# Routing a second layer's experts by groups of four batches inside its attention

### What is the reference?

```python
x = x + jnp.tanh(g_xattn[0]) * _L0_xattn_ref(_layernorm(x), ctx_1024, ctx_1024, ...)   # 16 heads of 8
x = x + jnp.tanh(g_ffn[0]) * _L0_ffn_ref(_layernorm(x), ...)                           # shared + 2 of 8 experts
x = x + jnp.tanh(g_xattn[1]) * _L1_xattn_ref(_layernorm(x), ctx_1024, ctx_1024, ...)   # 16 heads of 64
x = x + jnp.tanh(g_ffn[1]) * _L1_ffn_ref(_layernorm(x), ...)                           # below

# _L1_ffn_ref
logits = jnp.einsum('bsd,ed->bse', x, gate_w) + gate_b
scores = jax.nn.softmax(logits, axis=-1)
topk_scores, topk_idx = jax.lax.top_k(scores, 2)
dispatch = jnp.einsum('bsk,bske->bse', topk_scores, jax.nn.one_hot(topk_idx, 8))
for i in range(8):
    wi = w_flat[:, i:i + 1]
    h = jax.nn.relu(jnp.einsum('nd,hd->nh', x_flat * wi, w1[i]) + b1[i])
    y = jnp.einsum('nh,dh->nd', h, w2[i]) + b2[i]
    out = jnp.where(wi > 0, y, out)
```

### Which lines change?

The second attention and the second experts' phase become one block, `second_layer_phase`. Routing goes by groups of four batches: when a group has left the attention, its rows are normalised, transposed, given logits, picked, ranked, weighted and scattered while later batches are in the attention; the last group follows the attention. So that a row's slot is known before all rows are counted, each expert gets a region of 16 tiles (`REGION`) in DRAM, with 8 tiles beyond, 136 in all in place of 23. All 136 are written with zeros, in eight shares, from the queue of SP in the first attention's loop; the padding rows of the second layer go. A row number of zero stands for "none". When all are counted, a plan gives for each of 23 tiles its expert and its place, and SP loads the tile from that place. The constants of the routing are loaded at the end of the first attention, ahead of the second attention's weights. The expert buffers are put into the key and value buffers, the loops over tiles are unrolled, and the experts' phase that is left serves the first layer alone.

```diff
+REGION = B * S // 128
+NO_ROW = 65536.0
 # first_attention_phase, SP
             def experts_share(e):
                 sp.dma_start(k.wup[:, e, :], w['up0'][:, e]).then_inc(k.w_in[0], 16)
...
+                n = REGION + 1
+                part = slice(n * e, n * e + n) if isinstance(e, int) else bass.ds(n * e, n)
+                sp.dma_start(k.slots[1][part].rearrange('t s c -> s t c'), rows(k.zero_row[:, :], n)).then_inc(k.zeros_in_slots, 16)
+            sp.wait_ge(zero_row_set, 1)
             with sp.Fori(1, PAIRS) as i:
...
             experts_share(0)
...
+            for dst, src in [(k.router[:, :], w['router1']), (k.gate_b[:, :], w['gate_b4']), ...]:   # ten loads
+                sp.dma_start(dst, src).then_inc(k.route_in, 16)
             for dst, src in [(k.wk1[:, :], w['wk1']), ...]:
                 sp.dma_start(dst, src).then_inc(k.att1_in, 16)
 # second_layer_phase, PE
+            def turn_rows(g):
+                pe.wait_ge(rows_ready, GB * g + GB)
...
+                for s in range(GB):
+                    mm = nc.tensor.transpose(rows_ps[g][:, s, :], k.rowbuf[:, GB * g + s, 0:D], k.ident[:, :])
+                mm.then_inc(turned, 1)
+            def logits(g):
...
+                for s in range(GB):
+                    nc.tensor.matmul(lg_ps[g][:, E * s:E * s + E], xT[:, s, :], k.router[:, :], start=True, stop=False)
+                    mm = nc.tensor.matmul(lg_ps[g][:, E * s:E * s + E], ones_row[:, :], k.gate_b[:, E * s:E * s + E],
+                                          start=False, stop=True)
+            def ranks(g):
...
+                nc.tensor.matmul(rank_ps[g], k.before16[:, :], u, start=True, stop=False)
+                for back in range(1, GB + 1):
+                    mm = nc.tensor.matmul(rank_ps[g][:, back * E:], k.ones16[:, :], u[:, 0:(GB + 1 - back) * E],
+                                          start=False, stop=(back == GB))
             def step(b):
+                g = b // GB - 1
                 turn_probs(b, 0)
                 if b:
                     values(b - 1, 1)
+                if b % GB == 0 and b >= 2 * GB:
+                    ranks(g - 1)
+                if b % GB == 2 and g >= 0:
+                    turn_rows(g)
...
                 turn_probs(b, 1)
+                if b % GB == 2 and g >= 0:
+                    logits(g)
 # POOL
+                if stage == 0 and g >= 0:
+                    deviations(GROUPS + g)
+                if stage < 2 and g >= 1:
+                    for s in range(2 * stage, 2 * stage + 2):
+                        scatter(GB * (g - 1) + s)
 # DVE: 23 short operations for each group, between those of the attention; after the last group
+            plan(V.tensor_tensor(counts[:, :], run[:, :], k.region[:, :], ALU.subtract))
...
+            V.tensor_tensor(place[:, :], tile_at[:, :], k.iota_tile[:, :], ALU.add).then_inc(plan_ready, 1)
 # SP
+            for tile in range(NT):
+                at = sp.value_load(place[0:1, tile:tile + 1], min_val=0, max_val=E * REGION + E - 1)
+                if tile == 0:
+                    sp.wait_ge(scattered, 16 * B)
+                if tile >= R:
+                    sp.wait_ge(tile_out[tile % R], 16 * (tile // R))
+                sp.dma_start(xin[tile % R], slots_dram[at]).then_inc(tile_in[tile % R], 16)
 # first_experts_phase
+        nc.clear_and_free_semaphores(earlier_used)
```

More of the change, by code:

```diff
@@ L603, in second_attention_phase @@
     W1 = 8
+    NT = NTILES[1]
+    OPS = 23
+    tg = k.tg[:, 3:4]
+    slots_dram, out_dram = k.slots[1], k.outs[1]
     with ExitStack() as ctx:
-        t = Tools(nc, ctx, "att1", k.used)
+        t = Tools(nc, ctx, "lay1", k.used)
         xn = [t.sb(f"xn{i}", [128, D]) for i in range(2)]
@@ L617, in second_attention_phase @@
         centre = t.sb("centre", [128, B])
+        xT = t.sb("xT", [128, GB, S])
+        lg_sb, rank_sb = t.sb("lg", [128, GB, E]), t.sb("rank", [128, GB + 1, E])
+        pr, key, onehot, rest, at_slot = (t.sb(n, [128, GB, E]) for n in ("pr", "key", "onehot", "rest", "at_slot"))
+        uses = t.sb("uses", [128, GB + 1, E], BF16)
+        top, allp, i1, m2, i2, chosen = (t.sb(n, [128, GB]) for n in ("top", "allp", "i1", "m2", "i2", "chosen"))
+        weight = t.sb("weight", [128, B])
+        slot = t.sb("slot", [128, B], I32)
+        ones_row = t.sb("ones_row", [1, 128])
+        run = t.sb("run", [128, E])
+        counts, tiles, spare, ends = (t.sb(n, [128, E]) for n in ("counts", "tiles", "spare", "ends"))
+        over, upto_tiles = t.sb("over", [128, E, B]), t.sb("upto_tiles", [128, E, E])
+        past, past_spare = t.sb("past", [128, NT, E]), t.sb("past_spare", [128, NT, E])
+        tile_e, tile_at = t.sb("tile_e", [128, NT]), t.sb("tile_at", [128, NT])
+        expert, place, put_row = (t.sb(n, [128, NT], I32) for n in ("expert", "place", "put_row"))
+        ROW = ROWS[1]
+        xin = [k.kv_sb[r // 4][:, ROW * (r % 4):ROW * (r % 4) + ROW] for r in range(R)]
+        upw = [k.kv_sb[2][:, F * i:F * i + F] for i in range(4)]
+        y = [k.kv_sb[3][:, D * r:D * r + D] for r in range(R)]
+        hT = [k.kv_sb[3][:, 1024 + 512 * i:1024 + 512 * i + 512].rearrange("p (c s) -> p c s", c=FC) for i in range(2)]
+        upb = [t.sb(f"upb{i}", [128, FC]) for i in range(4)]
+        xt, yb = xn, xnT
         sc_ps = [[t.ps(f"sc_ps{hf}{r}", [128, G, S]) for r in range(2)] for hf in range(2)]
@@ L779, in _, with expert_turn, expert_up, expert_down @@
             values(B - 1, 1)
+            ranks(GROUPS - 2)
             project_out(B - 1)
+            turn_rows(GROUPS - 1)
+            logits(GROUPS - 1)
+            ranks(GROUPS - 1)
+            def expert_turn(tile):
+                pe.wait_ge(tile_in[tile % R], 16 * (tile // R + 1))
+                if tile:
+                    pe.wait_ge(xt_ready, tile)
+                nc.tensor.transpose(tr_ps, xin[tile % R][:, 0:D], k.ident[:, :]).then_inc(xt_made, 1)
+            def expert_up(tile):
+                pe.wait_ge(xt_ready, tile + 1)
+                pe.wait_ge(upw_ready, tile + 1)
+                if tile >= 4:
+                    pe.wait_ge(hT_ready, tile - 3)
+                for c in range(FC):
+                    mm = nc.tensor.matmul(up_ps[tile % 4][:, 128 * c:128 * c + 128], upw[tile % 4][:, 128 * c:128 * c + 128],
+                                          xt[tile % 2][:, :], start=True, stop=True)
+                mm.then_inc(up_made, 1)
+            def expert_down(tile):
+                e = pe.value_load(expert[0:1, tile:tile + 1], min_val=0, max_val=E - 1)
+                pe.wait_ge(hT_ready, tile + 1)
+                if tile >= 2:
+                    pe.wait_ge(yb_ready, tile - 1)
+                for c in range(FC):
+                    mm = nc.tensor.matmul(down_ps[tile % 2][:, 0:D], hT[tile % 2][:, c, :], k.wdn[:, e, c, :],
+                                          start=(c == 0), stop=(c == FC - 1))
+                mm.then_inc(down_made, 1)
+            pe.wait_ge(plan_ready, 1)
+            pe.wait_ge(k.w_in[1], 32 * E)
+            for tile in range(3):
+                expert_turn(tile)
+                if tile < 2:
+                    expert_up(tile)
+            for tile in range(NT):
+                if tile + 3 < NT:
+                    expert_turn(tile + 3)
+                if tile + 2 < NT:
+                    expert_up(tile + 2)
+                expert_down(tile)
         @block.scalar
@@ L836, in step @@
                     take_o(b - 1, 1)
+                if stage == 0 and g >= 1:
+                    take_ranks(g - 1)
+                if stage == 2 and g >= 0:
+                    take_rows(g)
                 if ahead:
@@ L839, in step @@
                 take_pT(b, 1)
+                if stage == 2 and g >= 0:
+                    take_logits(g)
                 if ahead:
@@ L846, in step @@
                     exponentials(b + 1, 1)
+                if stage == 1 and g >= 0:
+                    for s in range(2):
+                        row(GB * g + s)
                 if ahead:
@@ L852, in step @@
                     exponentials(b + 1, 2)
+                if stage == 1 and g >= 0:
+                    for s in range(2, GB):
+                        row(GB * g + s)
+                if stage == 2 and g >= 0:
+                    route_exponentials(g)
+                    tails(g)
+                if stage == 3 and g >= 0:
+                    for s in range(GB):
+                        weigh(GB * g + s)
             for j in range(2):
@@ L870, in _, with take_x, hidden @@
             take_o(B - 1, 1)
+            g = GROUPS - 1
+            take_ranks(g - 1)
+            for s in range(2):
+                row(GB * g + s)
+            tails(g)
+            take_rows(g)
+            route_exponentials(g)
+            for s in range(GB):
+                weigh(GB * g + s)
+            def take_x(tile):
+                act.wait_ge(xt_made, tile + 1)
+                if tile >= 2:
```

(160 more changed lines are left out.)

510 lines of the change are left out of this document (305 added, 205 removed).

### What does the profiler show before the change?

The page is one execution under the profiler, slowest core; times in us unless marked ns, Lnnn a source line. Parts: engine busy times, 40 slices in busy tenths (PEclk is TensorE's granted clock), DMA queues, the critical chain, the costliest instruction groups (busy, mean ns, idle before and its releaser), DMA issues. The chain is left out here.

```text
span 628.4 us, 14610 instructions
## 1 busy us (share of the span) xinstructions
PE 538.3 (86%) x4514; PEld 434.8 (69%) x4515; DVE 363.6 (58%) x957; ACT 364.6 (58%) x1138; POOL 357.9 (57%) x361
## 2 busy tenths in 40 slices
PE   5699999997999998999996798999999966007995
PEld 2365656655768768999964687888898856006995
DVE  5577778776383002344325799888988933701553
ACT  4789999993642664433345557676767641303663
POOL 4766666663237712445536788877878832360444
PEclk9899999999899999999998799999999995556999
DMA  3011111155401893222140054545334000022331
GB/s 105 6 55 60 59 59 59 59 194 168 174 17 57 325 336 129 75 69 71 52 145 2 8 201 147 183 171 194 109 136 161 2 2 9 34 101 67 95 91 42
DMA packets 34214, 63.30 MB, mean 101 GB/s; under 512 B 7280, under 2 KB 22640, under 8 KB 30800
## 3 DMA queue, kind: packets, MB, share of 16 engines
q1 hardware_dynamic: 27792, 41.51, 20.5%
q10 hardware_dynamic: 2592, 12.78, 5.2%
q0 software_dynamic: 3776, 8.31, 3.8%
HBM read 41.70 MB, written 26.50 MB: 109 GB/s over the span
## 5 line engine op out<-in xcount | busy, mean ns | idle before, releaser
L363 ACT ACTIVATE att_probs<-att_sc_ps,att_low 128x128 f32<-128x128 f32 x256 | 90.1, 380 | 2.3 <-DVE att_low L486 2.0
L435 POOL TENSOR_TENSOR att_probs<-att_probs,att_inv 128x512 f32<-128x512 f32 x64 | 66.5, 1041 | 43.6 <-DVE att_inv L506 43.6
L1411 POOL DMA_INDIRECT slots<-ffn_rowbuf,ffn_slot x48 | 48.8, 1016 | 53.8 <-ACT ffn_rowbuf L1341 21.3
L891 POOL TENSOR_TENSOR att_probs<-att_probs,att_low 128x512 f32<-128x512 f32 x64 | 66.7, 1042 | 17.0 <-DVE att_low L955 15.8
L896 POOL TENSOR_TENSOR att_probs<-att_probs,att_inv 128x512 f32<-128x512 f32 x64 | 67.6, 1056 | 15.3 <-DVE att_inv L962 15.2
L234 PE MATMUL att_sc_ps<-att_kT,att_qT 128*128 128x512 f32 x128 | 71.6, 648 | 2.0 <-issue 1.2
L1266 PE MATMUL ffn_bank<-ffn_xt,ffn_upw 128*128 128x128 f32 x496 | 69.8, 285 | 1.6 <-ACT ffn_xt L1358 1.5
L1419 POOL DMA_INDIRECT outs<-ffn_y,ffn_xin x39 | 37.8, 970 | 55.2 <-DVE ffn_y L1546 51.9
L1276 PE MATMUL ffn_bank<-kept_wdn,ffn_hT 128*128 x496 | 68.0, 281 | 0.6 <-issue 0.3
L1358 ACT ACTIVATE ffn_xt<-ffn_bank 128x128 f32<-128x128 f32 x62 | 17.2, 278 | 87.7 <-PE ffn_bank L1254 86.2
L1266 PEld LDWEIGHTS ffn_bank<-ffn_xt,ffn_upw 128*128 128x128 f32 x496 | 62.6, 198 | 4.1 <-ACT ffn_xt L1358 2.6
(11 more groups left out here) (198 smaller groups left out, 1154.6 us busy)
## 6 DMA issues: line engine op xcount, KB each, us to landing
kv<-kept_kv ACTq DMA_DIRECT2D x12, 1024.0 KB, 4.0
kept_kv<-kv SPq DMA_DIRECT2D x12, 1024.0 KB, 4.9
kept_wup<-in_up SPq DMA_DIRECT2D x16, 256.0 KB, 4.6
kept_wdn<-in_down SPq DMA_DIRECT2D x16, 256.0 KB, 5.3
ffn_xin<-slots SPq DMA_DIRECT2D x23, 128.5 KB, 2.2
ffn_xin<-slots SPq DMA_DIRECT2D x39, 65.0 KB, 1.8
slots<-in_padding SPq DMA_DIRECT2D x8, 260.0 KB, 3.7
slots<-in_padding SPq DMA_DIRECT2D x8, 257.0 KB, 5.8
```

The source lines that it names most:

```text
L363: last = nc.scalar.activation(p[:, hh, :], src[:, hh, :], ACT.Exp, bias=low[U * q + g][:, hh:hh + 1], scale=-1.0, accum_out=total[U * q + ...
L435: nc.gpsimd.tensor_tensor(p, p, wide(inv[U * q + g][:, :], S), ALU.mult).then_inc(probs_ready, 1)
L891: nc.gpsimd.tensor_tensor(p, p, wide(low[U * (b % 2) + g][:, :], S), ALU.subtract).then_inc(shifted, 1)
L1411: nc.gpsimd.indirect_dma_start(slots_dram.rearrange("t s c -> (t s) c"), bass.IndirectOffsetOnAxis(slot[p][:, b:b + 1], 0), rowbuf[p][:, b ...
```

### What were the times without the change?

| what | value |
|---|---|
| time, median of 3 runs | 630.71 us (629.5 to 631.31) |
| the profiled execution's own time | 630.23 us |
| its span | 628.4 us |
| mean granted TensorE clock | 0.935 of full |
| PE busy | 538.3 us (86%) |
| DVE busy | 363.6 us (58%) |
| ACT busy | 364.6 us (58%) |
| POOL busy | 357.9 us (57%) |
| moved by DMA | 63.30 MB |

### What did the forecast say?

It took the tail behind the second attention as a serial chain with TensorE largely idle, and TensorE as fully busy inside that attention. Sum: 630.7 - 30 + 12 + 2 + 8 + 1 = 624 us, range 606 to 645.

### Faster or slower?

Run time went up by 6.4%.

The kernel takes 670.56 us (median of 4 runs, 667.18 to 673.67) in place of 630.75 us (629.5 to 631.31): a ratio of 1.0643, 95% interval 1.0607 to 1.0679. It is 40 us slower; 624 us was forecast.

What follows compares the result with a forecast made beforehand.

Steps and rivals of the forecast that it cites:

- The tail: Behind the second attention: routing only the last four batches there takes some 23 us in place of 53, removing about 30 us.
- Late context loads: First attention: zero fills of 2.24 MB a share at about 360 GB/s, 6 us each, delay context loads by perhaps 2 us in all.
- The forecast's way to the slower side: Fills nearer 200 GB/s, 4 us of context waiting per pair of batches, weights 15 us late: about 650 us; slower 0.30.
- Late weights: End of first attention: the last two fill shares, 12 us, precede the second attention's weights; first experts' phase starts about 8 us later.
- The semaphore clear: One more semaphore clear in the kernel was put at 1 us.
- The interleaved routing: Second attention: three groups, each about 25 matmuls (2.2 us), some 30 short DVE operations and four scatters, add 12 us in all.

### Why was the prediction wrong?

The forecast was 30 us of gain behind the second attention against 23 us of costs, 624 us. The gain was right; the costs were 70.6 us.

**The tail.** It was said that routing four batches in place of sixteen behind the second attention removes about 30 us. It removed 28.3 us: 52.92 us before, 24.65 after. This held.

**Late context loads, said to be 2 us in all.** This step failed: they cost 21.8 us. The first attention loads a context for each batch just in time, and each fill of 2.24 MB was issued 4.9 to 6.5 us ahead of such a load, on the same queue. The fill took 11.3 us from issue to landing where 6 were put, and the load landed 0.1 to 0.2 us behind it, after 5.2 to 6.2 us in place of 1.7 to 2.5. For each pair of batches TensorE's weight load then waited up to 3.8 us, its granted clock fell (0.92 over a pair, 1.00 before), and the pair took 19.7 to 20.5 us in place of 16.6. Two things were mis-sized. The rate was taken as 360 GB/s, from a window with 101 GB/s at a DMA share of 0.28; with the DMA engines full, 252 to 309 GB/s were seen, and 2.24 MB in 11.3 us are 198. And the delay was treated as a small correction, though a load that met a fill waited for the whole rest of it. With the fills issued by ScalarE on its own queue, right behind a context load and 7.7 to 7.8 us ahead of the next, loads that met a fill landed after 2.6 to 4.3 us, a pair took 16.5 to 17.7 us, 2.1 us of lateness were left and the kernel took 642.2 us. There too the load landed 0.1 to 0.2 us behind the fill, although on another queue. So the traces point to the moment of the fill and not to its queue; no run changed one without the other. The forecast's way to the slower side had this mechanism: fills at 200 GB/s and 4 us of waiting for each pair. Its terms, with seven pairs, add up to some 657 us and not to 650.

The Trainium skill, DMA: Bandwidth & Descriptors, section "Queues, rings and completion order", says that each DMA engine goes round the queues it has work for, packet by packet, and takes descriptors of one queue in order. On one queue the trace agrees, with the load landing 0.1 to 0.2 us behind the fill; of a gain from taking turns no run here shows anything, as on two queues the load landed just as far behind.

**Late weights, said to be 8 us.** They cost 12.0 us after the last row of the first attention. That the last fills stand before the weights held; the size did not. The sum also put at nothing the ten added routing loads, which SP issues in 6.7 us between the last fills and the weights. With the fills moved to the first experts' phase that phase started at 155.03 us (155.35 before), so these loads cost nothing by themselves; what they cost beside the fills was not isolated. With the fills on ScalarE's queue 6.7 us of the 12.0 remain, while the weights share the DMA engines with the last fills. The semaphore clear, said to be 1 us, cost nothing that can be seen: the first experts' phase took 167.54 us, 167.65 before.

**The interleaved routing, said to be 12 us.** This step failed as well: the second attention grew by 36.8 us. The sum counted busy time: 25 matmuls of 90 ns a group, and short operations that fit into the idle share of the other engines. Part of that was mis-sized: the 16 logit instructions of a group took 2.7 us from first start to last end (563.37 to 566.07), 170 ns each, not 90. The larger error is the method, which put waits and the clock at nothing. Of the 36.8 us TensorE was idle for 13.1 and busy for 23.6. The busy part holds the added matmuls, some 8 us of them for three groups' logits, and also old matmuls made slower: from the first row written to the last the granted clock was 1.00 before and 0.92 after, some 29 us at the lower level, for which up to 14 us is an estimate. Four engines work through the batches in a fixed order and pass each tile on, so a piece put into one engine's order can hold up the engines behind it. With the twelve scatters held until after the attention it took 221.1 us, with the picks, ranks and weights held too 205.8: the scatters are worth 4 to 8 us of the 36.8, the picks and ranks 15.3, and statistics, transposes and logits the other 13.5, each with its part of the clock. Which single wait costs how much, and what the clock costs by itself, was not isolated.

**The main cause.** Two costs of like size ate a gain of 28.3 us. One is the fills, which delayed just-in-time loads and the weights: 33.8 us, of which nothing is left without fills in that stage and 8.8 us with the fills issued by ScalarE. The other is the routing pieces in the order of a tightly coupled loop: 36.8 us. With either cost alone the kernel would still be slower than before by 5 to 9 us.

### What carries over to other kernels?

Before a bulk transfer is put into a loop, look for loads that the loop needs at once. Here a 64 KB load that met a 2.24 MB fill landed right behind it, on the fill's queue or on another; issuing the fill earlier, right behind one such load, left the next one little to wait for. Take the time of the fill from issue to landing, in a stretch in which the DMA engines are full. Work moved into a loop in which several engines pass tiles along is not priced by its busy time or by idle shares: 12 us by that count were 36.8 us here, and TensorE's clock fell from 1.00 to 0.92 with the stalls. Price such a move on one group first, by the length of the steps that carry it.

### What did the runs show of the hardware?

Some of VectorE's small operations in the second attention end when an operation of GpSimd ends. In the kernel after, second row: the mean of one line over the three groups inside the loop; the same line took 0.19 us behind the loop, where GpSimd computes nothing (timeline, groups by line and form, timeline):

```profile
577.97 1.04 POOL L1133 TENSOR_TENSOR lay_probs<-lay_probs,lay_inv 128x512 f32<-128x512 f32 x1 [1.16 <-DVE lay_inv L1228]
577.99 1.06 DVE L1271 TENSOR_TENSOR lay_key<-lay_rest,lay_m 128x32 f32<-128x32 f32 x1
```

```profile
L1271 DVE TENSOR_TENSOR lay_key<-lay_rest,lay_m 128x32 f32<-128x32 f32 x3 | 3.2, 1060 | 0.1
```

```profile
597.84 0.19 DVE L1271 TENSOR_TENSOR lay_key<-lay_rest,lay_m 128x32 f32<-128x32 f32 x1
```

The Trainium skill, SBUF — State Buffer, section "Who interferes with whom", says that a VectorE instruction with two SBUF inputs contends with a GpSimd instruction that reads SBUF, and that whoever comes first blocks the other for its whole length. The trace agrees: 1.06 us beside GpSimd's 1.04, 0.19 without. The same section of the Trainium skill says that tensor_scalar can take the shared ports too, if its operands meet conditions; the run with one-tensor operations agrees, four of them taking 1.44 us in such a stretch. What these waits cost the kernel no run here shows.

In both kernels with fills in the first attention, a context load of 64 KB issued while a fill was in flight landed 0.1 to 0.2 us behind the fill, six times out of six, with both on SP's queue and with the fill on ACT's.

A fill of the same 2.24 MB by the same code landed after 11.3 us in one execution and after 12.3 us in another, and the first part of the kernel took 189.1 and 199.7 us with it.
